# Sub-layer norm weights in Scalar's copy; feed-forward ordered gates, then ups, with residual parts on Pool

### What is the reference?

```python
def _L0_attn_ref(x, wq, wk, wv, wo, ..., subln_w):     # 16 heads, two score maps each
    ...
    attn = attn1 - lambda_full * attn2
    rms = jax.lax.rsqrt(jnp.mean(attn * attn, axis=-1, keepdims=True) + EPS)
    attn = attn * rms * subln_w
    attn = attn * (1.0 - LAMBDA_INIT)
    attn = attn.reshape(b, t, NUM_HEADS * 2 * HEAD_DIM)
    return attn @ wo.T

def _L0_ffn_ref(x, w_gate_up, w_proj):
    wq_gu = ternary_quant(w_gate_up)                   # 4096 x 512
    gu = jnp.einsum('bsd,hd->bsh', x, wq_gu)
    gate, up = jnp.split(gu, 2, axis=-1)
    h = jax.nn.silu(gate) * up
    hn = rms_norm(h)
    wq_p = ternary_quant(w_proj)
    return jnp.einsum('bsh,dh->bsd', hn, wq_p)

x = x + _L0_xattn_ref(_layernorm(x), ctx_2048, mask, ...)
x = x + _L0_attn_ref(_layernorm(x), ...)
x = x + _L0_ffn_ref(_layernorm(x), ...)
```

### What does the change do?

The output weights are used as they arrive. The two Scalar copies of the transposed `y` take `subs` as a per-partition scale. In the feed-forward TensorE computes the four gate blocks, then the four up blocks; Vector does three sigmoids, the first product `h`, the fourth sigmoid, the other products; the two subtractions per block that make the residual parts of `h` move from Vector to Pool; the sum of squares is accumulated block by block ahead of each down-projection block instead of at once ahead of the last. The PSUM banks are dealt out anew.

```diff
--- before.py
+++ after.py
@@ -1211,7 +1211,6 @@
         var_done = m.sem("var_done")
         rs_done = m.sem("rs_done")
         y_done = m.sem("y_done")
-        dw_o_done = m.sem("dw_o_done")
         yT_ps = m.sem("yT_ps")
         yT_done = m.sem("yT_done")
         z_ps = m.sem("z_ps")
@@ -1245,10 +1244,10 @@
         ps_yT = (bank[0], bank[7])
         ps_z = bank[2:4]
         ps_zT = bank[1]
-        ps_g = [bank[n][:, 0:HB] for n in (0, 1, 2, 0)]
-        ps_u = [bank[n][:, 0:HB] for n in (3, 4, 6, 3)]
+        ps_g = [bank[n][:, 0:HB] for n in (0, 2, 3, 4)]
+        ps_u = [bank[n][:, 0:HB] for n in (5, 6, 1, 0)]
         ps_f = bank[7]
-        ps_sum = bank[5]
+        ps_sum = bank[2]
         ps_idle = bank[4]
         UT = HB // ROWS
 
@@ -1329,33 +1328,25 @@
             dve.wait_ge(zb_done[1], 1)
             nc.vector.tensor_tensor(zb[2][:, :, :], zr[:, :, :], zb[1][:, :, :], ALU.subtract).then_inc(zb_done[2], 1)
 
-            def third_part(n, step):
-
-                if n < 0:
-                    return
-                if step == 0:
-                    dve.wait_ge(hb_done[0], n + 1)
-                    nc.vector.tensor_tensor(hr[:, n, :], h[:, n, :], hb[0][:, n, :], ALU.subtract).then_inc(hr_done, 1)
-                else:
-                    dve.wait_ge(hb_done[1], n + 1)
-                    nc.vector.tensor_tensor(hb[2][:, n, :], hr[:, n, :], hb[1][:, n, :], ALU.subtract)\
-                      .then_inc(hb_done[2], 1)
-
-            for n in range(NB):
-
+            def sigmoid(n):
                 dve.wait_ge(en_done, n + 1)
                 nc.vector.tensor_scalar(en1[:, n, :], en[:, n, :], 1.0, None, ALU.add).then_inc(en1_done, 1)
-                third_part(n - 1, 0)
                 dve.wait_ge(en1_done, n + 1)
                 nc.vector.reciprocal(sig[:, n, :], en1[:, n, :]).then_inc(sig_done, 1)
                 dve.wait_ge(sig_done, n + 1)
                 nc.vector.tensor_tensor(gs[:, n, :], ps_g[n], sig[:, n, :], ALU.mult).then_inc(gs_done, 1)
-                third_part(n - 1, 1)
+
+            def hidden(n):
                 dve.wait_ge(gs_done, n + 1)
                 dve.wait_ge(u_ps, n + 1)
                 nc.vector.tensor_tensor(h[:, n, :], ps_u[n], gs[:, n, :], ALU.mult).then_inc(h_done, 1)
-            third_part(NB - 1, 0)
-            third_part(NB - 1, 1)
+
+            for n in range(NB - 1):
+                sigmoid(n)
+            hidden(0)
+            sigmoid(NB - 1)
+            for n in range(1, NB):
+                hidden(n)
             dve.wait_ge(ssum_ps, 1)
             nc.vector.tensor_scalar(fvar[:, :], ps_sum[0:ROWS, 0:1], 1.0 / H, FFN_EPS, ALU.mult, ALU.add)\
               .then_inc(fvar_done, 1)
@@ -1367,8 +1358,6 @@
         @block.gpsimd
         def _(pool):
 
-            pool.wait_ge(dw_o_in, 16)
-            nc.gpsimd.tensor_scalar(dw_o[:, :, :], dw_o[:, :, :], subs[:, 0:1], None, ALU.mult).then_inc(dw_o_done, 1)
             for i in range(2):
                 half_heads = slice(i * DHEADS // 2, (i + 1) * DHEADS // 2)
                 pool.wait_ge(var_done, i + 1)
@@ -1378,6 +1367,12 @@
             nc.gpsimd.tensor_scalar(veps[:, :], mv[:, 1:2], LN_EPS, None, ALU.add).then_inc(veps_done, 1)
             pool.wait_ge(veps_done, 1)
             nc.gpsimd.tensor_tensor(rstd[:, :], veps[:, :], neghalf[0:ROWS, 0:1], ALU.pow).then_inc(rstd_done, 1)
+            for n in range(NB):
+                pool.wait_ge(hb_done[0], n + 1)
+                nc.gpsimd.tensor_tensor(hr[:, n, :], h[:, n, :], hb[0][:, n, :], ALU.subtract).then_inc(hr_done, 1)
+                pool.wait_ge(hb_done[1], n + 1)
+                nc.gpsimd.tensor_tensor(hb[2][:, n, :], hr[:, n, :], hb[1][:, n, :], ALU.subtract)\
+                  .then_inc(hb_done[2], 1)
             pool.wait_ge(fvar_done, 1)
             nc.gpsimd.tensor_tensor(finv[:, :], fvar[:, :], neghalf[0:ROWS, 0:1], ALU.pow).then_inc(finv_done, 1)
 
@@ -1411,8 +1406,8 @@
             squares(1)
             for i in range(2):
                 act.wait_ge(yT_ps, i + 1)
-                nc.scalar.copy(yT[:, i * DC // 2:(i + 1) * DC // 2, :].rearrange("p c n -> p (c n)"),
-                               ps_yT[i][:, 0:DC // 2 * ROWS]).then_inc(yT_done, 1)
+                nc.scalar.activation(yT[:, i * DC // 2:(i + 1) * DC // 2, :].rearrange("p c n -> p (c n)"),
+                                     ps_yT[i][:, 0:DC // 2 * ROWS], ACT.Copy, scale=subs[:, 0:1]).then_inc(yT_done, 1)
             act.wait_ge(zT_ps, 1)
             nc.scalar.copy(zb[0][:, :, :].rearrange("p c n -> p (c n)"), ps_zT[:, 0:DC * ROWS]).then_inc(zb_done[0], 1)
             act.wait_ge(zr_done, 1)
@@ -1428,10 +1423,9 @@
                 act.wait_ge(hr_done, n + 1)
                 nc.scalar.copy(hb[1][:, n, :], hr[:, n, :]).then_inc(hb_done[1], 1)
 
-            gate(0)
             for n in range(NB):
-                if n + 1 < NB:
-                    gate(n + 1)
+                gate(n)
+            for n in range(NB):
                 parts(n)
 
         @block.tensor
@@ -1496,7 +1490,7 @@
                                                ident[0:ROWS, 0:ROWS])
                 last.then_inc(yT_ps, 1)
             pe.wait_ge(yT_done, 2)
-            pe.wait_ge(dw_o_done, 1)
+            pe.wait_ge(dw_o_in, 16)
             for i in range(2):
                 for c in range(DC):
                     last = nc.tensor.matmul(ps_z[i][0:ROWS, 0:D // 2], yT[:, c, :],
@@ -1512,10 +1506,10 @@
             keep_busy(28)
             pe.wait_ge(zb_done[2], 1)
             pe.wait_ge(gu_in, 64)
-            for n in range(NB):
-                for first, ps, done in ((0, ps_g, g_ps), (FT, ps_u, u_ps)):
-                    if n == NB - 1:
-                        pe.wait_ge(h_done, 1)
+            for first, ps, done in ((0, ps_g, g_ps), (FT, ps_u, u_ps)):
+                for n in range(NB):
+                    if first and n == NB - 1:
+                        pe.wait_ge(gs_done, 1)
                     for i in range(UT):
                         k = 0
                         for c in range(DC):
@@ -1526,14 +1520,15 @@
                                 k += 1
                     last.then_inc(done, 1)
             pe.wait_ge(pr_in, 16)
-            for n in range(NB):
-                if n == NB - 1:
-
-                    pe.wait_ge(hsq_done, NB)
-                    for t in range(FT):
-                        last = nc.tensor.matmul(ps_sum[0:ROWS, 0:2], hsq[:, t // UT, t % UT * ROWS:(t % UT + 1) * ROWS],
-                                                ones[:, 0:2], start=(t == 0), stop=(t == FT - 1))
-                    last.then_inc(ssum_ps, 1)
+
+            def squares_sum(n):
+                pe.wait_ge(hsq_done, n + 1)
+                for i in range(UT):
+                    last = nc.tensor.matmul(ps_sum[0:ROWS, 0:2], hsq[:, n, i * ROWS:(i + 1) * ROWS], ones[:, 0:2],
+                                            start=(n == 0 and i == 0), stop=(n == NB - 1 and i == UT - 1))
+                return last
+
+            def down(n):
                 pe.wait_ge(hb_done[2], n + 1)
                 for i in range(UT):
                     t = n * UT + i
@@ -1542,6 +1537,16 @@
                         last = nc.tensor.matmul(ps_f[0:ROWS, :], part[:, n, i * ROWS:(i + 1) * ROWS],
                                                 pr[:, k * DC:(k + 1) * DC, c, :],
                                                 start=(t == 0 and part is hb[0]), stop=(t == FT - 1 and part is hb[2]))
+                return last
+
+            for n in range(NB):
+                if n == 0:
+                    pe.wait_ge(gs_done, 2)
+                if n < NB - 1:
+                    squares_sum(n)
+                else:
+                    squares_sum(n).then_inc(ssum_ps, 1)
+                last = down(n)
             last.then_inc(f_ps, 1)
```

### What did one profiled run look like?

The page is one execution under the profiler, slowest core; times in us unless marked ns, Lnnn a source line. Parts: engine busy times, 40 slices in busy tenths (PEclk is TensorE's granted clock), DMA queues, the critical chain, the costliest instruction groups (busy, mean ns, idle before and its releaser), DMA issues. The chain is left out here.

```text
span 930.9 us, 15226 instructions; the slowest of 8 cores (908.8 to 930.9 us)
## 1 busy us (share of the span) xinstructions
PE 867.8 (93%) x4964; PEld 684.4 (74%) x4964; DVE 680.7 (73%) x1608; ACT 514.0 (55%) x1064; POOL 382.9 (41%) x468
## 2 busy tenths in 40 slices
PE   5789999999999999999999999989999999999997
PEld 4568687777776777777777777767777777776785
DVE  5565689998775899997758999977588787552335
ACT  3354368777443787784427878744276666522312
POOL 2266115665661366657623656576231100100310
PEclk9899999999999999999999999999999999999589
DMA  9515122234120132331202322321012221302700
GB/s 254 175 57 203 35 67 70 74 93 141 35 63 29 63 97 63 97 120 62 63 12 71 95 74 81 107 92 40 23 57 74 92 68 46 121 17 66 252 2 7
DMA packets 41775, 75.87 MB, mean 81 GB/s; under 512 B 4512, under 2 KB 16800, under 8 KB 40544
## 3 DMA queue, kind: packets, MB, share of 16 engines
q1 hardware_dynamic: 41696, 74.89, 25.6%
HBM read 64.26 MB, written 10.62 MB: 80 GB/s over the span
## 5 line engine op out<-in xcount | busy, mean ns | idle before, releaser
L776 ACT CAST x_pT_hi<-x_ps_pT 128x512 fp32r<-128x512 f32 x256 | 149.6, 584 | 134.8 <-PE x_ps_oT L609 123.0
L584 PE MATMUL x_ps_s<-x_kT_hi,x_q 128*128 128x512 f32 x512 | 209.2, 414 | 13.1 <-DVE x_max_new L940 10.4
L955 DVE TENSOR_TENSOR x_pT_lo<-x_ps_pT,x_pT_hi 128x512 fp32r<-128x512 f32 x256 | 175.5, 687 | 47.3 <-ACT x_pT_hi L776 45.4
L597 PE MATMUL x_ps_pT<-all_ident,all_p 128*128 128x128 f32 x1024 | 153.8, 273 | 4.9 <-DVE x_pT_lo L955 4.9
L597 PEld LDWEIGHTS x_ps_pT<-all_ident,all_p 128*128 128x128 f32 x1024 | 126.2, 141 | 38.8 <-DVE x_pT_lo L955 8.5
L761 ACT ACTIVATE all_p<-all_p,x_max_new 128x1024 f32<-128x1024 f32 x128 | 147.6, 1153 | 5.9 <-DVE x_max_new L940 5.7
L584 PEld LDWEIGHTS x_ps_s<-x_kT_hi,x_q 128*128 128x128 f32 x512 | 96.1, 188 | 48.9 <-DVE x_max_new L940 14.5
L609 PE MATMUL x_ps_oT<-x_pT_hi,x_v_hi 128*128 128x512 f32 x256 | 121.5, 475 | 1.0 <-ACT x_oT L782 1.0
L940 DVE CUSTOM_DVE_ANT_0 all_p<-x_ps_s,all_mask,x_max_mid 128x512 f32<-128x512 f32 x128 | 94.6, 744 | 14.4 <-PE x_ps_s L584 14.0
L609 PE MATMUL x_ps_oT<-x_pT_lo,x_v_hi 128*128 128x512 f32 x256 | 101.2, 395 | 0.0
L609 PE MATMUL x_ps_oT<-x_pT_hi,x_v_lo 128*128 128x512 f32 x256 | 100.8, 394 | 0.0
(11 more groups left out here) (222 smaller groups left out, 1738.1 us busy)
## 6 DMA issues: line engine op xcount, KB each, us to landing
x_q<-q_dram SPq DMA_DIRECT2D x30, 512.0 KB, 3.5
all_tw<-in_ffn_w SPq DMA_DIRECT2D x48, 256.0 KB, 2.7
x_c_in<-in_context SPq DMA_DIRECT2D x32, 256.0 KB, 2.9
ternary_dram<-x_trT SPq DMA_DIRECT2D x48, 128.0 KB, 1.7
all_p<-in_Wq SPq DMA_DIRECT2D x4, 1024.0 KB, 19.4
q_dram<-x_q SPq DMA_DIRECT2D x8, 512.0 KB, 3.1
all_mask<-in_mask SPq DMA_DIRECT2D x8, 512.0 KB, 6.0
x_c_in<-in_Wo SPq DMA_DIRECT2D x8, 512.0 KB, 3.6
```

Of the source, the lines that this page charges most:

```text
L584: last = nc.tensor.matmul(ps_s[n % 2][:, :], q[:, unit % 2, a, r * P:(r + 1) * P], b[:, u // QT, c * BANK:(c + 1) * BANK], start=(k == 0), ...
L597: last = nc.tensor.transpose(ps_pT[n % 2][:, r * P:(r + 1) * P], p[:, u % 2, r, e * P:(e + 1) * P], ident[:, :])
L776: nc.scalar.copy(pT_hi[:, n % 2, :], ps_pT[n % 2][:, :]).then_inc(pT_hi_done, 1)
L955: nc.vector.tensor_tensor(pT_lo[:, n % 2, :], ps_pT[n % 2][:, :], f32(pT_hi[:, n % 2, :]), ALU.subtract).then_inc(pT_lo_done, 1)
```

### What were the times without the change?

| | |
|---|---|
| runs | 930.53, 933.09, 936.33 us; median 933.09 |
| profiled execution, slowest core (7) | span 930.9 us |
| busy on core 7 | PE 93%, DVE 73%, ACT 55%, POOL 41% |
| Pool idle on core 7 while the blocks of `h` are worked on | 899.6 to 923.8 us |
| the three Vector operations on the first gate block (+1, reciprocal, product) | 904.51 to 907.04 us |
| down projection begins on core 7, with no gap after the ups | 913.86 us |
| its last matmuls and the sums of squares end | 926.2 us |

### What was expected?

Bound in the last 77 us: TensorE, with hardly a gap, and its granted clock. 933.1 - 15.5 + 1 = 918.6 us, then 921 for one core's late clock fall; range 915 to 932.

### What happened to the run time?

Change in run time: -1.1%.

| | before | after |
|---|---|---|
| time | 934.71 us, median of 4 (930.53 to 1004.56) | 923.11 us, median of 4 (921.28 to 923.34) |
| ratio after to before | | 0.9887, 95% interval 0.9861 to 0.9913 |
| profiled execution, slowest core | 930.9 us (core 7) | 919.5 us (core 0) |

The 1004.56 us is an execution in which whole dies ran at a lower clock; the ratios here leave such executions out, the medians don't. The change made the kernel 1.1% faster.

What follows compares the result with a forecast made beforehand.

Steps and rivals of the forecast that it cites:

- largest term: First score to first gate matmul: every core comes to 35.1 - 2.4 = 32.7 us, so 15.5 us off core 7.
- late fall of the clock on one core: Tail, about 875 us: one of eight cores falls late, at 1.5 us or more; hence 921 instead of 918.6 us.
- The hold-up of Vector by Pool: While Pool multiplies the output weights, Vector's small product takes 3.40 us instead of 0.29; 3.1 us go.
- The clock as the large part: Six cores drop to 1.2 GHz within two microseconds of the stall, for over 20 us; 12.4 of the 15.5 us.
- the stall itself: Wait at Vector's small product, on the chain that ends last: 3.1 us go with Pool's multiplication.
- The cost in the feed-forward: First down-projection block waits for Vector's sigmoids and Pool's parts, about 0.6 us each: about 1 us lost.
- the same copies: Copies that now multiply by the weights: claimed to be the same copies as before; no added time given.
- The rival: Light activity drops the clock anyway, only the stall goes: 931 us, 934 with Pool-Vector hold-up; no separate chance given.

### Why was the prediction right?

The forecast was 921 us, and the change took 934.7 us to 923.1. It was right in the direction, in the mechanism and nearly in the size. Its largest term was too large by 3.8 us, for two reasons told below, and 2.4 us that it added for a late fall of the clock on one core made up for part of that: to this extent the closeness of 921 to 923 is luck.

**Main cause.** Pool's multiplication of the 128x2048 output weights held up a small product of Vector that TensorE waits for, and this idle time of TensorE (2.0 to 2.6 us on six of eight cores) let its granted clock go to the lower level, 1.2 GHz, for over 20 us on these six. With the multiplication gone the slowest core keeps 2.4 GHz until near the last pair of heads: from the first score matmul of the tail to the first gate matmul it needs 36.5 us instead of 48.2. Moving the norm weights into the copies alone, with the old feed-forward, gave 923.2 us; putting Pool's multiplication back with the new feed-forward gave 932.9 us, the same as the kernel before on that chip (932.1). So within the noise the whole gain is the first part's.

**The hold-up of Vector by Pool: right.** The prediction read from the trace that a product of 0.29 us took 3.40 us while Pool ran. After the change all are 0.29 us; with Pool's work back one of them takes 1.9 to 3.5 us again on every core. The Trainium skill, "SBUF — State Buffer", section "SBUF: two separate sides", says why: Vector and GpSimd share a pair of ports, taken as an exclusive lock, and a Vector operation with two SBUF inputs needs it. The traces agree in this: the product with two SBUF inputs waits, while on a core with Pool's multiplication put back the maximum, which reads PSUM, takes 0.69 us and the reciprocal, with one SBUF input, 0.15 us within Pool's operation and ahead of the held product, as elsewhere. In the length they differ: by that section of the Trainium skill the pair is held for the whole instruction, and here the product ended 3.9 to 4.0 us behind the start of Pool's operation, whose recorded length is 5.5 us.

**The clock as the large part: right, and now shown.** The prediction gave 3.1 us to the stall itself and the other 12.4 of its 15.5 us to the clock, on the evidence that six cores fell within two microseconds of the stall. That was a coincidence in time until tested. A reciprocal of 2.95 us on Vector in the same place, with no work on Pool, brought the time back to 932.4 us; the same reciprocal with 44 useless matmuls on TensorE during the wait took 924.8 us. So what TensorE does in the wait is worth 7.6 us of the kernel's time. The delay itself shows as some 1.6 us (924.8 against 923.1, not measured side by side). On a single core that began at full clock the fall costs 11.5 us: 47.2 against 35.6 us from the first score matmul to the first gate matmul, both with a wait of 1.65 us. The stall itself was worth less than the 3.1 us: TensorE's idle time on the slowest core was 1.96 us, as about 1.1 us of the product's delay passes while TensorE still has work. This fits the Trainium skill, "TensorE: Matmul & The Clock Gate", section "What's actually happening", by which the clock's gate follows how busy TensorE has recently been. The busy share of the profile is no measure of that: it is 5.00 of 5.00 us on a core at the lower level.

**The size of the gain: the term of 15.5 us was too large.** It took the 35.1 us that the best core before needs from the first score matmul to the first gate matmul, less that core's stall of 2.4 us, and expected each core to come to 32.7 us. The slowest core came to 36.5, and the eight to 34.7 to 36.5 us. One part of the 3.8 us between is the stall: its 2.4 us are the delay of the product, and TensorE was idle for only 1.23 of them, so about 1.1 us of the 2.4 could not be gained. The changed kernel shows this on the one core without a late fall of the clock: it needs 34.70 us, of which 0.9 are lost because its first twelve score matmuls ran at the lower level, and the 33.8 us left are the way at full clock. The other part, 2.7 us, is the late fall: five cores, the slowest among them, began at full clock and fell near the last pairs of heads for about 7 us, and two more for about 3.5 us. The prediction had seen this late fall on one core before, where the others were already at the lower level, priced it at "1.5 us or more" and added 2.4 us to its sum for one core; it was 2.7 us on the slowest core and came on seven of eight cores.

The gain on the slowest core adds up the same way. Before it had 33.8 us, 1.96 of idle time, 0.9 for a lower clock in its first twelve score matmuls and 11.5 for the fall behind the stall, 48.2 in all; after it has 33.8 and 2.7. The 0.9 us have nothing to do with the change, as they come before the stall and other cores have them after the change too.

**The cost in the feed-forward: right in place, a little high.** Forecast was a wait of the first down block worth about 1 us. The block begins 0.84 us later, held by Pool's second subtraction (0.67 us each, forecast 0.6), and 0.39 us is left at the end, because the sums of squares now lie partly in that wait. Pool and Vector don't hold each other up there: Vector's products next to Pool's take 0.41 us as before (0.42). They read one of their inputs from PSUM, so products of two SBUF tensors beside such short work of Pool were not tried. The copies with the scale were not quite "the same copies": each takes 0.37 us instead of 0.27, and the second one lies on the path.

**The rival: fell, but one piece of it is real.** It said that the light activity of this stage drops the clock anyway, which would have left 931 us. The clock does fall without a stall, as just said, on most cores, but only near the last pairs, and 923 us stands. What drops it there was not tested. What was too simple is "the stall drops the clock": with a wait of 1.65 us four cores of eight fell and four did not. Which of them falls was not settled.

### What carries over to other kernels?

Look at the granted clock of every core by window, not only at busy shares: PE was 5.00 of 5.00 busy both at 1.00 and at 0.50, and only the count of matmuls and the clock column told them apart. An idle time of TensorE of 1.65 us inside a stage of short fp32 matmuls made the kernel 9 us longer here, so when you weigh the removal of a wait ask what clock follows it; if the wait must stay, matmuls with no use of their result through it gave back 7.6 of these 9 us. Read the worth of a stall from the idle time of the engine that waits, not from the delay of what it waits for: 1.2 us against 2.4 on one core. A large Pool operation that reads and writes SBUF is not "off the path" because its result is needed late: look at what Vector does during its span, above all products of two SBUF tensors.

### What did the runs show of the hardware beyond the expectation?

- Vector's product ended 3.88 to 4.01 us after the start of Pool's operation on all sixteen cores of the two profiled kernels that have it (the one before, and the changed one with it put back), wherever in between it began. So its length (1.94 to 3.71 us) is set by how early it comes, and cores with an otherwise equal stage got stalls of different lengths. Pool's recorded span is 5.5 us, and a further two-input product of Vector within its last part took 0.29 us; whether the recorded end is late or the hold is let go early is open.
- In these sixteen cases the nine with a product of 3.28 us or more all went to the lower clock behind it, and the seven with 2.69 us or less did not. TensorE's idle time there was 1.86 to 2.62 us in the nine and at most 1.23 us in the seven; the 1.65 us of the late reciprocal on Vector lie between, and there four cores fell and four did not.
- Once fallen behind the stall, no core came back before the runs of useless bf16 matmuls behind the last pair, over 20 us later, although PE was busy all the time by the profile. Where the clock was low already in the first twelve score matmuls (4.51 us for the twelve, before the stall), it was back after about 3.5 us, with nothing but fp32 matmuls on TensorE; why the one comes back and the other doesn't is open.
- The late fall without a stall came on seven of eight cores of the changed kernel. With the reciprocal of 2.95 us put in at the third pair none of the four cores that kept their clock behind the wait had it, and with the wait filled three of eight. Why a delay earlier on spares a core the late fall is open.
